# One-hot slot lookup split 32 by 16 instead of 64 by 8 in an expert-choice block

**Profile.** One profiled execution on the slowest core, in us unless ns is written; L12 is line 12 of the kernel. 1 busy time (PEld: TensorE's weight loads), 2 busy tenths in 40 slices (PEclk: granted clock), 3 DMA queues, 4 the chain that ended last, 5 costly groups with the idle time before them and its releaser, 6 DMA issues.

```text
span 450.9 us, 8439 instructions
## 1 busy us (share of the span) xinstructions
PE 339.6 (75%) x2939; PEld 122.6 (27%) x2939; DVE 274.4 (61%) x820; ACT 284.3 (63%) x332; POOL 196.0 (43%) x194
## 2 busy tenths in 40 slices
PE   2489999999999999999999993200149999098840
PEld 2222223222222222232222221000036554043330
DVE  5619487669668677876794267799875554051100
ACT  5379999999998999999999990000005444033220
POOL 6729235236145144352360022000046888888664
PEclk9979999999999999999999996555558999688895
DMA  5652423052061150340430102400012565455322
GB/s 145 142 192 80 111 64 104 26 145 70 25 196 44 57 157 28 104 110 4 132 84 11 64 1 73 141 0 1 0 36 73 151 141 99 59 94 106 49 23 23
DMA packets 40880, 35.68 MB, mean 79 GB/s; under 512 B 4444, under 2 KB 38524, under 8 KB 40708
## 3 DMA queue, kind: packets, MB, share of 16 engines
q1 hardware_dynamic: 33540, 28.01, 21.5%
q0 software_dynamic: 6144, 6.43, 8.9%
q10 hardware_dynamic: 1152, 0.66, 0.6%
HBM read 13.80 MB, written 8.54 MB: 50 GB/s over the span
## 4 chain that ended last, share of the span: by engine, by line
PE 34%; DVE 20%; POOL 17%; issue 12%; ACT 9%; DMA 5%; DVEq 1%; POOLq 1%; SPq 0%; ACTq 0%
PE acc L1485 16%; POOL out L768 9%; PE acc L1471 9%; ACT probs L514 8%; PE acc L1374 5%; POOL qk_aug L754 4%; DVE qk_aug L1187 4%; DMA out<-qk_aug,idx_out 2%; DVE xhat L804 1%; DVE nn L941 1%; PE acc L1379 1%; DVE st L809 1%; DVE pv_sb L927 1%; POOL rs L615 1%; POOL xg L623 1%
## 5 line engine op out<-in xcount | busy, mean ns | idle before, releaser
L514 ACT ACTIVATE probs<-acc 128x1024 f32<-128x1024 f32 x256 | 238.7, 1072 | 14.2 <-PE acc L1471 13.6
L1485 PE MATMUL acc<-probs,v_aug 128*32 128x512 f32 x1024 | 136.8, 607 | 5.1 <-DVE pv_sb L927 4.2
L1471 PE MATMUL acc<-qk_aug 64*128 64x512 bf16 x512 | 81.2, 387 | 8.2 <-DMA qk_aug<-k_part 7.1
L754 POOL DMA_INDIRECT qk_aug<-h_rows,idx_in x32 | 35.3, 1104 | 63.1 <-issue 60.2
L768 POOL DMA_INDIRECT out<-qk_aug,idx_out x32 | 52.8, 1649 | 14.4 <-issue 9.1
L927 DVE STREAM_TRANSPOSE pv_sb<-acc 128x512 f32<-128x512 f32 x32 | 22.6, 707 | 25.6 <-PE acc L1485 25.6
L1471 PEld LDWEIGHTS acc<-qk_aug 64*128 64x128 bf16 x512 | 17.0, 94 | 76.2 <-ACT probs L514 58.4
L1485 PEld LDWEIGHTS acc<-probs,v_aug 128*32 128x32 f32 x1024 | 20.2, 108 | 55.9 <-issue 33.3
L561 ACT ACTIVATE qk_aug<-acc 128x256 f32<-128x256 f32 x2 | 0.8, 384 | 52.7 <-PE acc L1646 52.7
L633 POOL CAST q_part<-qf 128x512 bf16<-128x512 f32 x7 | 4.3, 610 | 66.6 <-DVE qf L836 66.6
L1661 PE MATMUL acc<-probs,qk_aug 128*128 128x512 f32 x56 | 30.2, 691 | 0.0
(11 more groups left out here) (192 smaller groups left out, 520.4 us busy)
## 6 DMA issues: line engine op xcount, KB each, us to landing
qk_aug<-q_part SPq DMA_DIRECT2D x48, 128.0 KB, 2.4
qk_aug<-k_part SPq DMA_DIRECT2D x45, 128.0 KB, 2.6
h_rows<-h2e SPq DMA_DIRECT2D x8, 528.0 KB, 3.0
qk_aug<-in_w SPq DMA_DIRECT2D x16, 256.0 KB, 3.3
x_in_sb<-in_x SPq DMA_DIRECT2D x8, 256.0 KB, 2.9
mod_b<-mod_rows SPq DMA_DIRECT2D x1, 2048.0 KB, 7.3
out<-x SPq DMA_DIRECT2D x8, 256.0 KB, 2.5
qk_aug<-h_rows,idx_in POOLq DMA_INDIRECT x32, 2.9
```

The source lines that it names most:

```text
L514: nc.scalar.activation(probs[u % 4][:, 2 * half:2 * half + 2, :], pairs[(2 * g + half) % PAIRS], ACT.Exp).then_inc(s["exp_done"], 1)
L754: nc.gpsimd.indirect_dma_start(rows[q][:, c, :], None, h2_dram[:, :], bass.IndirectOffsetOnAxis(ap=idx_in[q][:, c:c + 1], axis=0)).then_in ...
L1471: ins = mm(pairs[pair % PAIRS][:, side, :], side_rows(k_aug[b.par], side, hp, slice(kt * P, (kt + 1) * P)), side_rows(q_aug[b.par], side, ...
L1485: ins = mm(pv_bank[32 * j:32 * j + VC, :], v_aug[b.par][:, kt, hg * HG + j, :], probs[u % 4][:, j, :], start=kt == 0, stop=kt == T - 1, sk ...
```

**Old kernel.**

| what | value |
|---|---|
| median of three executions | 452.82 us (451.76 to 454.31) |
| profiled execution | 452.69 us |
| its span | 450.9 us |
| DVE busy over the span | 274.4 us (61%) |
| POOL busy over the span | 196.0 us (43%) |
| share of the chain that ended last: POOL | 17% |
| first gather starts at | 331.44 us of the span |
| last scatter starts at | 443.80 us of the span |

**Task.**

```python
route_prob = softmax(xf @ Ws + bs, axis=-1).T          # 8 x 4096
route_vals, routes = top_k(route_prob, 512)            # per expert
xin = xf[routes]                                       # gather 512 rows
h = gelu(einsum('ekd,edf->ekf', xin, W1) + b1)
out = (einsum('ekf,efd->ekd', h, W2) + b2) * route_vals[..., None]
final = zeros(4096, 128).at[routes.reshape(-1)].add(out)   # scatter-add
x = x + gb * final
```

**Modification.** A slot number is cut into 32 high values and 16 low ones. `hot` has half the columns, `eq_col` and both halves of `ids` twice as many. The product has 32 rows and 32 columns where it had 64 and 16, so `index` writes the gathers' list in four pieces of 32 partitions in place of two of 64. The list kept for the scatters, made by two more such operations before, is now one copy of the gathers' list. The columns of the constants array are laid out anew.

```diff
-SR = 64
+SR = 32
 SC = CAP // SR
...
-C_ID, C_BLK, C_LOW, C_IOTA, C_HEAD, C_TILE, C_COL, C_P, C_MASK, C_N = 0, 128, 256, 384, 448, 480, 512, 520, 521, 522
+C_ID, C_BLK, C_LOW, C_IOTA, C_COL, C_HEAD, C_TILE, C_P, C_MASK, C_N = 0, 128, 256, 384, 416, 432, 464, 496, 497, 498
...
-                    pool.wait_ge(s["idx_ready"], 2 * e + 2)
+                    pool.wait_ge(s["idx_ready"], P // SR * (e + 1))
...
-                for dst, done in ((idx_in[q][:, :], "idx_ready"), (idx_all[:, pick(e), :].rearrange("p a c -> p (a c)"), "idx_kept")):
-                    for r in range(P // SR):
-                        half = slice(r * CC, (r + 1) * CC)
-                        nc.vector.scalar_tensor_tensor(dst[r * SR:(r + 1) * SR, :], idx_f[:, 1, half], float(P), idx_f[:, 0, half],
-                                                       ALU.mult, ALU.add).then_inc(s[done], 1)
+                for r in range(P // SR):
+                    cols_ = slice(r * CC, (r + 1) * CC)
+                    nc.vector.scalar_tensor_tensor(idx_in[q][r * SR:(r + 1) * SR, :], idx_f[:, 1, cols_], float(P), idx_f[:, 0, cols_],
+                                                   ALU.mult, ALU.add).then_inc(s["idx_ready"], 1)
+                dve.wait_ge(s["idx_ready"], P // SR * (e + 1))
+                nc.vector.tensor_copy(idx_all[:, pick(e), :].rearrange("p a c -> p (a c)"), idx_in[q][:, :]
+                                      ).then_inc(s["idx_kept"], 1)
...
-                dve.wait_ge(s["idx_kept"], 2 * e + 2)
+                dve.wait_ge(s["idx_kept"], e + 1)
```

**Forecast.** POOL, issuing gathers and scatters almost without a gap, was taken to set the end. Waits inside DVE operations fall by 2.1 us, the first lists give back 0.3 us: 451.0 us, 80% range 449.0 to 453.2 us.

**Outcome.** Run time stayed within half a per cent, down by 0.42%.

| | before | after |
|---|---|---|
| median of 15 executions each | 452.76 us | 450.44 us |
| ratio, with its 95% interval | | 0.9958 (0.9944 to 0.9971) |
| span of the profiled execution | 450.9 us | 448.3 us |
| DVE busy | 274.4 us | 271.8 us |
| the 64 indirect issues of POOL, summed | 88.1 us | 84.8 us |

The kernel is 0.42% faster. The last scatter starts 2.58 us earlier than before (441.22 against 443.80 us), and 0.42 us of that is already there when the first prepare starts (324.94 against 325.36 us). The code ahead of that point differs only in the layout and size of the constants, and in all the profiles of this case the first prepare starts between 323.73 and 325.51 us. So that part is taken to belong to these two executions and not to the change, and the last line of the table is the one to explain: 2.16 us.

The account below looks back on a forecast made before the run.

Parts of the forecast that it names:

- one term that was right in kind and too small: On POOL, indirect issues starting inside DVE's hot builds wait for them; shorter builds cut the expected wait about 38%, 2.1 us.
- one that had the wrong sign: Index lists of the first three experts: DVE savings and added list writes cancel, so 0 to 0.3 us later in all.
- The way to be slower that was feared: POOL issues fall into longer low one-hots and products, first three lists 0.3 us later each: 453.7 us; slower given 0.08.
- A tensor-tensor operation of 512 elements: On DVE, should take some 690 ns, from 420 ns for 256 elements and 1219 ns for 1024.
- The product with a scalar: On DVE, per expert, the product expected to grow by some 0.15 us.
- Two more list writes of 160 ns: On DVE, the gathers' list costs two more operations of 160 ns ahead of its gathers.
- The step that failed: Less DVE work, about 0.4 us per expert, and two added list writes cancel: first three lists 0 to 0.3 us later.

**Why the prediction was right.**

The forecast of 451.0 us came out at 450.44 us, by way of one term that was right in kind and too small and one that had the wrong sign. That the two times lie so near is partly luck: the issues fell by 1.2 us more than forecast and the first gather came 0.5 us earlier where the lists were to come up to 0.3 us later, but 1.6 us of new waiting for index lists took most of that back.

- **The cause.** The forecast said that an indirect issue of POOL that starts inside a tensor-tensor operation of DVE waits until that operation ends, that the hot build (one half of the one-hot array of the slots' high part) of 1.22 us is the longest such operation, and that the change cuts it to about 0.69 us. This is the main cause of the measured gain. The 64 issues of gathers and scatters fell from 88.1 to 84.8 us in sum. With the hot builds alone cut into operations of 512 elements, at the old 64 by 8 split, the issues fell to 85.1 us and the kernel took 450.84 us, 0.36% less than before (0.22 to 0.50%), although DVE did more work and the first index list came no earlier. With the build in one operation of 2.28 us the issues rose to 93.2 us and the kernel took 459.33 us. In that run a gather that started inside the build ended 0.82 us after the build's end; alone such an issue takes 0.95 us.
- **How an issue is held.** In the kernel before, a gather that started 0.32 us into a tensor-tensor operation with one input in PSUM took the 0.95 us of one alone. The Trainium skill, "SBUF — State Buffer", section "Who interferes with whom", says that a VectorE instruction with two inputs in SBUF contends with a GpSimd instruction that reads SBUF; the traces agree: an issue here reads its index list from SBUF, the hot build has two inputs there and held the gather, and the operation with one input in PSUM did not. The same section of the Trainium skill says that whichever issues first blocks the other for the whole instruction (it says so of VectorE's two-port modes); here held gathers ended 0.8 to 0.9 us and held scatters 1.4 to 1.5 us after the end of one DVE operation, even where the next had begun by then. One scatter was held longer, in the kernel with builds in four operations and TensorE starting by quarters: it took 2.71 us and ended 1.43 us after the second of two operations of 512 elements, so an issue is not always let go between two of them.
- **Its size.** The forecast weighed each DVE operation by half its length squared and had the waits fall by 38% of some 5.5 us, 2.1 us. They fell by 3.3 us. Both factors were too small: against 0.95 us for a gather and 1.56 us for a scatter, the held issues ran over by about 6.8 us in sum before and 3.4 us after, half as much (the first gather left out, which took 1.25 us in every kernel). A part of this is where the issues happen to fall among the DVE operations, and no run separates it: with the copied list alone, whose hot builds are as long as before, the issues summed to 87.2 us, 0.9 us less. The way to be slower that was feared, issues held by the longer low one-hot and its products, came too: four of the ten held issues after began there, and ran over by 0.3 to 0.4 us each. POOL spent 1.6 us of the gain again, waiting 1.1 us longer for the third expert's list and 0.5 us for the fourth's. Only the lists of the first three experts were thought to be waited for.
- **The DVE operations.** A tensor-tensor operation of 512 elements was taken as 690 ns and took 682 to 694 ns. The product with a scalar was to grow by some 0.15 us and grew by 0.04 us (329 to 373 ns). Two more list writes of 160 ns were right: the four took 0.70 us where two took 0.34 us.
- **The step that failed: the lists.** It was said that less DVE work and the two added list writes cancel, and that the first three index lists come 0 to 0.3 us later in all. The first gather started 0.51 us earlier after the first prepare. The step left TensorE out: with 32 weight columns in place of 64 the first product of 32 matmuls took 1.12 us, not 2.07 us. Both ran in a stretch with a granted clock of 0.50, the lower level of 1.2 GHz, into which TensorE came from the threshold search with its few short matmuls (0.9 us busy in the 5 us from 320 us on); within a product the matmuls started 27 against 53 ns apart. When the changed kernel was given 64 weight columns again, with the same DVE operations and the same issues (84.9 us in sum), its first gather started 0.90 us later than in the changed kernel and it took 452.72 us, no faster than before (ratio 0.9982 to 1.0015). So the narrower weights are the second condition of the gain: without them the lists come so late that the shorter issues become waiting (3.68 us for the third expert's list and 1.21 us for the fourth's, against 2.27 and 0.30 us before).
- **The copied list.** The forecast gave no worth to the copy that now makes the scatters' list. With this copy alone, at the old split, the kernel took 453.00 us, no faster than before (ratio 0.9987 to 1.0020).

What stays open is how the gain splits between the two causes. In the profiles about half of the 2.16 us comes before the fourth expert's gathers and half behind, but both causes act in the first half. Starting TensorE's product by quarters of the hot array on top of the build in four operations brought the first gather 0.43 us earlier and took 450.39 against 450.84 us, and their intervals overlap. Nor is it explained in full why the kernel with four operations at the old split gains 0.36% and the changed kernel with 64 weight columns nothing, at nearly the same sum of issues (85.1 and 84.9 us): the profiles account for about half of the 1.9 us between their medians.

**What to carry to other kernels.**

Where GpSimd issues indirect DMAs back to back, look for issues that are longer than their neighbours and see which VectorE operation with two SBUF inputs they started in: cutting that operation into pieces can pay even if VectorE works longer for it. Before counting on it, see whether GpSimd will then wait for something else, here the next index list. In a product of many small matmuls the number of weight columns can set the pace, so it can pay to narrow the weights and widen the moving operand; only 64 by 16, 64 by 32 and 32 by 32 columns were tried here.

**What the runs showed of the hardware that was not expected.**

- At a granted clock of 0.50, 32 pairs of weight load and matmul took 2.07 us with 64 weight and 16 moving columns, 2.04 us with 64 and 32 (two of the 32 pairs with 32 and 32), and 1.12 us with 32 and 32. A part of each is a pause until the second half of the hot array was there, and the last matmul's run to its end; apart from that, the matmuls started 53, 53 and 27 ns apart (medians of the starts in the traces). Doubling the moving columns cost nothing there, and halving the weight columns halved the time between starts. The Trainium skill, "TensorE: Matmul & The Clock Gate", section "LDWEIGHTS (loading the stationary operand)", puts a weight load at its columns divided by 1.2 in ns, which gives an estimate of 53 and 27 ns; at this clock the traces agree. In the stretches with a granted clock of 1.00, for the later experts, the starts lie 32 ns apart with 64 weight columns and 25 ns with 32, well below that figure for 64, so there the measured numbers decide: the narrower weights gain much less, 0.97 against 1.18 us for most of these products.
- One VectorE operation can triple a GpSimd issue of an indirect DMA: a gather that takes 0.95 us alone took 2.89 us behind an operation of 2.28 us, and a scatter that takes 1.55 us took 3.48 us.
